# Routing scratch into PSUM and the end of softplus to GpSimd in a two-layer attention, scan and expert kernel

**Profile.** How to read it: one execution, slowest core, us unless ns; L and a number is a source line. 1 busy time by engine, 2 the same in 40 slices (tenths; PEclk the granted TensorE clock), 3 DMA queues, 4 the chain that set the end, 5 groups by cost and what they waited for, 6 DMA issues and landing times.

```text
span 968.1 us, 15221 instructions
## 1 busy us (share of the span) xinstructions
PE 782.5 (81%) x4404; PEld 551.6 (57%) x4404; DVE 808.3 (83%) x1499; ACT 591.6 (61%) x1230; POOL 598.3 (62%) x564
## 2 busy tenths in 40 slices
PE   4999977868999899867899699867999767459972
PEld 2667645545676567545567477545677454237641
DVE  3253776999999999998999889988999889999772
ACT  2535654747586867657577857567577846366641
POOL 0000215759385948488577958478576968797673
PEclk9997987987999999978999899978999897659995
DMA  7800183212232332041233332042233432324641
GB/s 243 276 1 1 43 266 94 55 61 62 56 98 81 105 88 77 23 125 49 77 99 89 104 92 78 22 116 57 75 91 84 122 96 70 90 72 132 181 116 46
DMA packets 87155, 89.89 MB, mean 93 GB/s; under 512 B 9138, under 2 KB 60194, under 8 KB 86562
## 3 DMA queue, kind: packets, MB, share of 16 engines
q1 hardware_dynamic: 85026, 84.73, 31.0%
q0 software_dynamic: 2048, 4.20, 1.4%
HBM read 66.99 MB, written 21.91 MB: 92 GB/s over the span
## 4 chain that ended last, share of the span: by engine, by line
DVE 34%; PE 26%; issue 18%; POOL 14%; ACT 5%; SPq 2%; DMA 1%; DVEq 0%; POOLq 0%; ACTq 0%
DVE st L1454 10%; PE work L907 5%; POOL st L1636 5%; PE work L913 5%; DVE b_row L1443 3%; DVE acc L1312 3%; POOL y L1643 3%; DVE cv L1341 3%; DVE dbu L1443 2%; POOL xs_dram L1601 2%; POOL fe L1619 2%; PE work L821 2%; PE work L948 1%; PE work L1010 1%; PE work L938 1%
## 5 line engine op out<-in xcount | busy, mean ns | idle before, releaser
L1636 POOL TENSOR_TENSOR st<-st,Cs 128x512 f32<-128x512 f32 x249 | 317.1, 1282 | 163.8 <-DVE st L1454 139.1
L1051 ACT ACTIVATE dA<-delta,Aneg 128x512 f32<-128x512 f32 x256 | 176.6, 723 | 38.4 <-DVE st L1454 36.5
L1454 DVE TENSOR_TENSOR_SCAN st<-dA,dbu 128x512 f32<-128x512 f32 x128 | 154.9, 1210 | 10.2 <-ACT dA L1051 9.8
L907 PE MATMUL work<-xnT,w_w1a 128*128 128x512 f32 x256 | 139.5, 652 | 14.7 <-ACT hid L1051 12.4
L1454 DVE TENSOR_TENSOR_SCAN st<-dA,b_row 128x512 f32<-128x512 f32 x123 | 148.8, 1210 | 2.4 <-DVE acc L1312 1.5
L913 PEld LDWEIGHTS work<-w_w2a,hid 128*128 128x128 f32 x1024 | 132.5, 205 | 28.5 <-issue 10.5
L913 PE MATMUL work<-w_w2a,hid 128*128 128x128 f32 x1024 | 135.6, 290 | 8.7 <-DVEq L1368 7.9
L1643 POOL TENSOR_TENSOR y<-y,st 128x512 f32<-128x512 f32 x105 | 134.9, 1285 | 4.3
L1051 ACT ACTIVATE hid<-work,w_b1a 128x512 f32<-128x512 f32 x128 | 87.5, 689 | 75.4 <-PE work L907 70.9
L978 PE MATMUL yacc<-w_ident,st 128*128 128x128 f32 x448 | 78.2, 306 | 29.2 <-POOL st L1636 29.2
L1312 DVE SCALAR_TENSOR_TENSOR acc<-work,gates,acc 128x128 f32<-128x128 f32 x256 | 70.9, 340 | 34.6 <-PE work L913 34.4
(11 more groups left out here) (212 smaller groups left out, 1308.3 us busy)
## 6 DMA issues: line engine op xcount, KB each, us to landing
Cs<-c_dram SPq DMA_DIRECT2D x128, 256.0 KB, 3.4
hs<-w1f_dram SPq DMA_DIRECT2D x60, 258.0 KB, 3.0
xs_dram<-fe SPq DMA_DIRECT2D x34, 256.0 KB, 4.1
xs_in<-xs_dram SPq DMA_DIRECT2D x60, 64.0 KB
ys_dram<-ys SPq DMA_DIRECT2D x12, 256.0 KB, 3.7
w_w1f<-in_w1f_dram SPq DMA_DIRECT2D x1, 2064.0 KB, 7.8
w1f_dram<-w_w1f SPq DMA_DIRECT2D x1, 2064.0 KB, 7.3
x_in<-in_x_dram SPq DMA_DIRECT2D x8, 256.0 KB, 4.0
```

What stands on the lines that cost most here:

```text
L907: last = mm(w[:], W["w1a"][:, i * 128:(i + 1) * 128], xnT[:], start=True, stop=True)
L1051: return nc.scalar.activation(out, in_, func, **k)
L1454: V.tensor_tensor_scan(state(s), dA[:, s % DECAYS], (dbu0, rows_bank(n, b))[h][:], 0.0, ALU.mult, ALU.add).then_inc(sig["scan"], 1)
L1636: G.tensor_tensor(state(s), state(s), Cs[:, b.of(NS, n) % C_BUFS], ALU.mult).then_inc(sig["P"], 1)
```

**Old kernel.**

| | before |
|---|---|
| median of 3 runs | 970.54 us (968.39 to 974.35) |
| profiled execution, its own time | 969.87 us |
| its span in the trace | 968.1 us |
| VectorE (DVE) busy | 808.3 us, 83% |
| TensorE (PE) busy | 782.5 us, 81% |
| GpSimd (POOL) busy | 598.3 us, 62% |
| ScalarE (ACT) busy | 591.6 us, 61% |
| chain that ended last | DVE 34%, PE 26%, issue 18%, POOL 14%, ACT 5% |

**Reference program.**

```python
x = L0_attn_x                                     # 8 x 512 x 128
xn = layernorm(x)
s = attention(xn)                                 # diagonal masked out
g = silu(experts2of8(xn))                         # dense, 256 wide, gates from the top 2
x = x + s * g
xn = layernorm(x)
# selective scan (256 inner channels, 16 states)
h = rmsnorm(xn, norm_w)
xi, z = split(h @ in_proj_w.T)
xi = silu(causal_conv(xi))
dt, Bm, Cm = split(xi @ x_proj_w.T, [8, 24])
delta = softplus(dt @ dt_proj_w.T + dt_proj_b)
A = -exp(A_log)
state = state * exp(delta[t] * A) + delta[t] * Bm[t] * xi[t]   # for each t
y = sum(state * Cm[t]) + xi * D
s = (y * silu(z)) @ out_proj_w.T + xn
# one of eight experts for each token (512 wide)
expert = argmax(xn @ centroids.T)
alpha = sigmoid(sum(xn * centroids[expert]))
y = ys[expert]      # ys[e] = xn + relu(layernorm(xn)*gamma[e]+beta[e] @ W1[e].T + b1[e]) @ W2[e].T + b2[e]
g = silu(alpha * y + (1 - alpha) * xn)
x = x + s * g
```

**Patch.** The gates' and the routing's small tables (gt, gp, eq, oh2, more, endt, posr, upto and others) are no longer SBUF tensors but parts of the PSUM bank that the step's matmul wrote, beside its result; the bank is given back at the end of the step. The token's largest score is reduced twice, once into PSUM. Alpha's addition of one is an activation on ScalarE. In softplus, ScalarE writes 1 + exp(-|x|) into du in place of the bank, takes its Ln, and then subtracts one again; the three steps after it run on GpSimd, which adds a wait on du before hT is written. The delta banks are given back after Abs. Both clearings of the row buffers stand ahead of the program on SyncE's queue. The places, lags and some banks in ROWS, OWN and OWN_BANKS are other ones; of them the rows of the steps touched are shown.

```diff
@@ -60,329 +60,329 @@  (ROWS)
...
-    ("A", "gl", 0, 0.09322, 2, 0, 7, 0),
-    ("A", "gate", 0, 0.10736, 2, 0, 7, None),
-    ("H", "sc", 0, 0.55182, 6, 1, -3, 0),
-    ("H", "al", 0, 1.12131, 7, 3, 2, None),
-    ("H", "rk", 0, 0.63740, 3, 0, 2, 3),
-    ("H", "dl", 0, 0.71201, 2, -1, -2, 3),
-    ("H", "ln", 0, 0.81986, -1, -3, -3, None),
-    ("H", "dl", 1, 0.81688, -1, 5, -3, 2),
-    ("H", "du", 0, 0.86334, -2, 1, 0, None),
-    ("H", "du", 1, 0.86386, 3, 1, 0, None),
-    ("P", "save", 0, 0.01296, 1, 0, 0, None),
...
+    ("A", "gl", 0, 0.03257, 2, -1, 7, 3),
+    ("A", "gate", 0, 0.12518, 2, -3, 7, None),
+    ("H", "sc", 0, 0.53148, 2, 2, -3, 1),
+    ("H", "al", 0, 2.11981, 7, -2, 2, None),
+    ("H", "rk", 0, 0.61856, 3, 2, 2, 3),
+    ("H", "dl", 0, 0.71959, 1, -1, -2, 2),
+    ("H", "ln", 0, 0.76131, 1, -3, -3, None),
+    ("H", "dl", 1, 0.75157, 0, 5, -3, 2),
+    ("H", "du", 0, 0.90567, -2, 1, -1, None),
+    ("H", "du", 1, 0.86868, 3, 1, 1, None),
+    ("P", "save", 0, -0.89748, 1, 0, 0, None),
...
@@ -537,11 +537,7 @@
         cv = sb("cv", [128, NH, T])
         gm = sb("gm", [128, NT])
         gr = sb("gr", [128, NT])
-        gt = sb("gt", [128, NT, E])
-        gp = sb("gp", [128, NT, E])
-        eq = sb("eq", [128, NT, E])
         oh1 = sb("oh1", [128, NT, E])
-        oh2 = sb("oh2", [128, NT, E])
         gates = sb("gates", [128, NT, E])
         hid = sb("hid", [128, 4, T])
         acc = sb("acc", [128, NT, D])
@@ -568,18 +564,11 @@
         alpha = sb("alpha", [128, 4, NT])
         ohr = sb("ohr", [128, 2, NT, E])
         ohb = sb("ohb", [128, 2, NT, E], BF16)
-        more = sb("more", [128, E, ROOM])
         ntile = sb("ntile", [128, E])
-        endt = sb("endt", [128, E])
         ones8 = sb("ones8", [128, E])
-        posr = sb("posr", [128, 2 * NT, E])
         posf = sb("posf", [128, 2, NT])
         pos = sb("pos", [128, 2, NT], U32)
-        moved = sb("moved", [128, 2, NT])
-        shift8 = sb("shift8", [128, E])
         gpos = sb("gpos", [128, 2, 2, NT], U32)
-        upto = sb("upto", [1, ST, E])
-        texf = sb("texf", [1, ST])
         skip = sb("skip", [1, ST])
         texp = sb("texp", [1, 2, ST], I32)
         slot = sb("slot", [1, 2, ST], I32)
@@ -611,7 +600,7 @@
         sig = {n: sem(n) for n in (
             "x_in0", "x_in1", "mean0", "rstd0", "xn0", "smax", "g_in", "g_exp", "gates", "gT", "hot",
-            "ab", "e_out", "e_one", "sp", "du0", "du1", "a_exp", "alpha", "r0", "r1", "siluF_e",
+            "e_out", "e_one", "sp", "du0", "du1", "a_exp", "a_first", "alpha", "r0", "r1", "siluF_e",
             "g1", "B_in", "dA", "dBu", "scan", "P", "y_sum0", "yt", "y_sum1", "y0", "y1", "yo", "opx", "s1", "ot", "out")}
 
         ys_out = (sig["ys_out0"], sig["ys_out1"])
@@ -761,7 +750,6 @@
                     sp.wait_ge(prep_dve, 3)
                     sp.dma_start(w1f_dram.rearrange("(e d) k -> d e k", e=E), W["w1f"][:].rearrange("p (e k) -> p e k", e=E)
                                  ).then_inc(sig["w1f_out"], 16)
-                    clear_rows(1)
 
             def clear_rows(p):
 
@@ -779,6 +767,7 @@
 
             sp.wait_ge(prep_dve, 1)
             clear_rows(0)
+            clear_rows(1)
             for g, step, n in program("sp"):
                 do(g, step, Batch(n))
             sp.wait_ge(sig["out"], 16 * NB)
@@ -1071,7 +1060,9 @@
                     go(xnT[:], w[:], ACT.Copy).then_inc(fr, 1)
                 elif name == "gl":
                     act.wait_ge(sig["g_in"], b.of(1, 1))
-                    go(gp[:], gt[:], ACT.Exp).then_inc(sig["g_exp"], 1)
+                    w = bank(g, step, b)
+                    n = NT * E
+                    go(w[:, 5 * n:6 * n], w[:, n:2 * n], ACT.Exp).then_inc(sig["g_exp"], 1)
                 elif name == "q":
                     filled(act, g, step, b)
                     go(qT, w[:], ACT.Identity, bias=bqs[:], scale=1.0 / D).then_inc(fr, 1)
@@ -1099,6 +1090,7 @@
                     go(tiles(bank(g, ("m", E - 1), b)[:]), acc[:], ACT.Tanh).then_inc(sig["siluA_e"], 1)
                 elif name == "hT":
                     filled(act, g, step, b)
+                    since(act, sig["du1"], b.of(1))
                     go(hT, w[:], ACT.Copy).then_inc(fr, 1)
                 elif name == "xn":
                     act.wait_ge(sig["rstd0"], b.of(1, 1))
@@ -1143,22 +1135,29 @@
                     last.then_inc(sig["bc_mid"], 1)
                 elif name == "sc":
                     act.wait_ge(sig["hot"], b.of(1, 1))
-                    go(alpha[:, b.n % 4], am[:], ACT.Exp, scale=-1.0).then_inc(sig["a_exp"], 1)
+                    p = alpha[:, b.n % 4]
+                    go(p, am[:], ACT.Exp, scale=-1.0).then_inc(sig["a_first"], 1)
+                    act.wait_ge(sig["a_first"], b.of(1, 1))
+                    go(p, p, ACT.Identity, bias=1.0).then_inc(sig["a_exp"], 1)
                 elif name == "dl":
 
                     filled(act, g, step, b)
                     if i == 1:
                         filled(act, g, ("sc", 0), b)
                     go(rl[:, i], w[:], ACT.Relu, bias=W["dtb"][:, i:i + 1])
-                    go(ab[:, i], w[:], ACT.Abs, bias=W["dtb"][:, i:i + 1]).then_inc(sig["ab"], 1)
-                    act.wait_ge(sig["ab"], b.of(NH, i + 1))
+                    go(ab[:, i], w[:], ACT.Abs, bias=W["dtb"][:, i:i + 1]).then_inc(free_of(g, step, b), 1)
+                    emptied(act, g, step, b)
                     go(ab[:, i], ab[:, i], ACT.Exp, scale=-1.0).then_inc(sig["e_out"], 1)
                     act.wait_ge(sig["e_out"], b.of(NH, i + 1))
-                    go(w[:], ab[:, i], ACT.Identity, bias=1.0).then_inc(sig["e_one"], 1)
+                    if b.n > 1:
+                        filled(act, "C", ("op", 0), b + -2)
+                    go(du[:, par, i], ab[:, i], ACT.Identity, bias=1.0).then_inc(sig["e_one"], 1)
                 elif name == "ln":
                     for h in range(NH):
                         act.wait_ge(sig["e_one"], b.of(NH, h + 1))
-                        go(cv[:, h], bank(g, ("dl", h), b)[:], ACT.Ln).then_inc(sig["sp"], 1)
+                        go(cv[:, h], du[:, par, h], ACT.Ln)
+                    for h in range(NH):
+                        go(du[:, par, h], du[:, par, h], ACT.Identity, bias=-1.0).then_inc(sig["sp"], 1)
 
             def f_step(g, step, b):
                 name, i = step
@@ -1253,11 +1252,14 @@
 
             def first_max(g, p, m, e, hot):
 
-                lk(g, V.tensor_reduce(m[:], p[:], AX.X, ALU.max))
-                lk(g, V.tensor_tensor(e[:], p[:], spread8(m[:]), ALU.is_equal))
-                lk(g, V.tensor_tensor(e[:], e[:], tiles8(W["first"]), ALU.mult))
-                lk(g, V.tensor_reduce(gr[:], e[:], AX.X, ALU.max))
-                lk(g, V.tensor_tensor(hot[:], e[:], spread8(gr[:]), ALU.is_equal))
+                lk(g, V.tensor_reduce(m, p, AX.X, ALU.max))
+                lk(g, V.tensor_tensor(e, p, spread8(m), ALU.is_equal))
+                lk(g, V.tensor_tensor(e, e, tiles8(W["first"]), ALU.mult))
+                lk(g, V.tensor_reduce(gr[:], e, AX.X, ALU.max))
+                lk(g, V.tensor_tensor(hot, e, spread8(gr[:]), ALU.is_equal))
+
+            def beside(w, k):
+                return w[:, k * NT * E:(k + 1) * NT * E].rearrange("p (i e) -> p i e", e=E)
 
             def tiles8(t):
                 return t[:].rearrange("p (i e) -> p i e", e=E)
@@ -1279,28 +1281,31 @@
                     V.tensor_reduce(nmax[:, i:i + 1], w[:], AX.X, ALU.max, negate=True).then_inc(sig["smax"], 1)
                 elif name == "gl":
                     filled(dve, g, step, b)
-                    wl = w[:, 0:NT * E].rearrange("p (i e) -> p i e", e=E)
-                    lk(g, V.tensor_reduce(gm[:], wl, AX.X, ALU.max))
-                    V.tensor_tensor(gt[:], wl, spread8(gm[:]), ALU.subtract).then_inc(sig["g_in"], 1)
+                    gt = beside(w, 1)
+                    lk(g, V.tensor_reduce(gm[:], beside(w, 0), AX.X, ALU.max))
+                    V.tensor_tensor(gt, beside(w, 0), spread8(gm[:]), ALU.subtract).then_inc(sig["g_in"], 1)
+                elif name == "gate":
+
+                    w = bank(g, ("gl", 0), b)
+                    gt, eq, oh2, gp = (beside(w, k) for k in (1, 2, 3, 5))
+                    total = w[:, 6 * NT * E:6 * NT * E + NT]
+                    dve.wait_ge(sig["g_exp"], b.of(1, 1))
                     dve.wait_ge(sig["g_in"], b.of(1, 1))
-                    dve.sem_inc(fr, 1)
-                elif name == "gate":
-
-                    dve.wait_ge(sig["g_exp"], b.of(1, 1))
-                    emptied(dve, g, ("gl", 0), b)
-                    lk(g, V.scalar_tensor_tensor(eq[:], gt[:], 0.0, tiles8(W["first"]), ALU.is_equal, ALU.mult))
-                    lk(g, V.tensor_reduce(gr[:], eq[:], AX.X, ALU.max))
-                    lk(g, V.tensor_tensor(oh1[:], eq[:], spread8(gr[:]), ALU.is_equal))
```

(122 more changed lines are left out.)

**Outcome.** The kernel now needs 5.2% less time.

| | before | after |
|---|---|---|
| median of 4 runs each | 972.44 us (968.39 to 974.75) | 921.40 us (919.54 to 922.10) |
| ratio, 95% interval | | 0.9476 (0.9437 to 0.9516) |
| VectorE busy | 808.3 us | 752.4 us |
| GpSimd busy | 598.3 us | 658.0 us |
| ScalarE busy | 591.6 us | 598.1 us |

A forecast was written before the change was run, and what follows sets the result against it. The prediction took VectorE to lead, with TensorE close behind. About 63 us leave VectorE; nearly half is given back to waits for TensorE and bursts on GpSimd, so 34 us remain: 936 us, range 908 to 968.

The forecast's parts named there:

- 63 us off VectorE: On VectorE, softplus' steps and slow small operations leave or shorten, less some 2 us of added reductions: about 63 of 808 us.
- nearly half given back: Of the 63 us, nearly half is lost to waits for TensorE and to bursts on GpSimd; 34 us remain.
- That VectorE paces the kernel: Where the change acts VectorE leads, busy 94.7 of 100 us from 300 to 400, with TensorE close behind at 89.1.
- That GpSimd has room for 61 us: GpSimd, busy 70.0 and 81.7 of 100 us in two windows, can take 48 softplus operations of 1.27 us, 61 us.
- strongest way to a slower kernel: Longer softplus chain and GpSimd pace the scan, a third of 61 us on the path, new TensorE waits: near 985 us; slower 0.11.
- The longer hold of the gates' PSUM bank: The gates' PSUM bank is held longer, the delta banks much shorter; no time was put on either.
- Softplus' 33 us: Softplus' three steps leave VectorE: 48 operations of about 0.69 us, 33 us in all.
- The small operations: With one operand in PSUM, VectorE's slow small operations take about 0.19 us: 6.5 us saved on w_first's product, 5.4 on ohr.
- the 13 us estimated for similar ones: On VectorE, operations similar to the slow small ones also get shorter, saving about 13 us, an estimate.
- The early clearing of rows: The earlier clearing of rows falls where the scan hasn't begun and should cost nothing.

**Why the time came out inside the forecast, and which steps of it were wrong.**

The forecast was 936 us in a range of 908 to 968, as 63 us off VectorE less nearly half given back. The kernel took 921.40 us against 972.44, a ratio of 0.9476 (0.9437 to 0.9516).

**The main cause.** The gain needs the relief of VectorE and the new places (the changed kernel's order of work, with its lags and PSUM banks) together. With the whole change at the old places, those of the kernel before, VectorE was relieved nearly as much (757.3 us busy, 752.4 in the changed kernel, 808.3 before), and the kernel took 1022.29 us, 50 us more than before. Even with GpSimd's three softplus steps left out there, so that the relief cost GpSimd nothing, it took 958.71 us, only 1.6% less than before. At the new places the same omission gave 917.04 us, and the changed kernel takes 921.40. The new places do three things: they hide GpSimd's added 61 us (64 us of cost at the old places, about 4 at the new, where the intervals overlap), they keep TensorE from waiting for the PSUM banks that the change holds longer (28.5 us over the run at the old places, no such wait at the new), and they turn VectorE's freed time into time of the kernel. The gain lies in the first 24 of a batch's 32 scans, 637.6 us before and 576.5 after over the eight batches; the last eight together got longer, from 172.9 to 182.8 us.

**That VectorE paces the kernel** was the first step. It is true of the changed kernel: with the small tables put back in SBUF and alpha's addition back on VectorE, VectorE was busy 30.0 us longer and the kernel took 942.22 us, 20.8 more; with 32.9 us of statistics that nobody uses put on VectorE where softplus had stood it took 944.98 us, 23.6 more. Of the kernel before it was true for part of a batch only, though VectorE was busy 94.7 of 100 us in mid run: a batch's scans have ends and middles, and the hundred-microsecond windows averaged over them. In the first 24 scans VectorE led (585.6 of 637.6 us busy over the eight batches), and there relief went with shorter scans at the old places too: in the run without GpSimd's three steps VectorE was busy 23.2 us less in them, and they took 17.6 us less. In the last four scans of a batch GpSimd was the full engine already before: 99.5 of 101.8 us over the seven batches that have a next one, with VectorE at 88.7. Softplus' steps had stood there: in the same run VectorE was busy 26.0 us less in these scans, and they took 2.6 us less. This is that stretch of the fourth batch as a window of the trace before, with GpSimd busy 14.66 of 15.17 us (its bounds and length in us, then busy us and instructions of PE, PEld, DVE, ACT and POOL, the granted clock, the DMA share and GB/s):

```profile
539.81:554.98 15.17, 11.20 (x60) 7.83 (x58) 12.92 (x21) 11.19 (x24) 14.66 (x16) 0.91 0.32 90
```

**That GpSimd has room for 61 us** was read from its mean load, 70 to 82 of 100 us. The size was right (59.7 us), the reading was not: at the old places the added operations stand at the end of a batch, where it had none. There the last four scans of one batch took 21.81 us with them and 14.66 us without, and TensorE waited 69.2 us over the run for states that GpSimd had still to multiply, against 29.2 us in the kernel before and 3.3 us in the changed one. The forecast had this as its strongest way to a slower kernel, near 985 us, with a third of the 61 us on the path. At the old places it happened and cost all of it; softplus moved alone took 1033.65 us. The new places, which the forecast named only as a risk, are what prevented it. So that the time fell into the range is in part luck: the forecast gave the new places no gain, and without them the same change lies 54 us above the range.

**The longer hold of the gates' PSUM bank** stood in the forecast without a price. At the old places it has one. With only the small tables moved to PSUM and alpha's addition to ScalarE, VectorE was busy 21 us less and the kernel took 967.80 us, 5 less than before on that chip: TensorE waited 28.7 us for the banks of the gates and the routing (0.5 before), 8.0 us of it ahead of the first scan, which started 7.9 us later. How much of the other 20.7 us lay on the path is not shown. In the changed kernel, at other places and banks, this wait is gone.

**The 63 us off VectorE** came to 55.9. Softplus' 33 us went in full. The small operations fell as forecast to about 0.19 us, and the 13 us estimated for similar ones came to about 16 by their groups, but 9.3 us came back in an operation that the forecast left out: the cast of ohr into ohb, SBUF to SBUF, went from 1.5 to 10.8 us in all.

**Nearly half given back** was too much. The two additions at the new places cost 0.7 to 0.8 of VectorE's added busy time (20.8 of 30.0 us and 23.6 of 29.7), so about a quarter is given back. If the two add up (that was not run), 921.4 + 20.8 + 23.6 = 965.8 us is an estimate for the new places with VectorE's old load, and about 7 us of the 51 are the places' own.

**The early clearing of rows** was forecast to cost nothing. No run isolates it; the first scan starts at 131.3 us in place of 127.3, and whether the clearing has a part in that stays open.

What stays open is which of the moved places, lags and banks matter most. Moving du alone a few steps ahead at the old places (1022.95 us) and moving two other things off the batch's end (1020.85 us) both changed nothing: the first turned a wait for du into a wait for state buffers, the second set up a wait of ScalarE for gathered rows. TensorE's mean granted clock moved too (0.893 of full speed before, 0.868 with the change at the old places, 0.917 in the changed kernel), and no run parts it from the rest.

**What to carry to other kernels.**

Before work goes to an engine with a low mean load, read that engine's load in the stretch where the work must run: here 62% over the span was 97% in the last four scans of a batch (14.66 of 15.17 us), and 61 us of added work cost 64 us. A full engine is a warning and not yet the limit: in the changed kernel GpSimd was busy 78.0 of 80.8 us in the last four scans of seven batches, and leaving its three steps out (57.5 of 80.3 us) did not shorten them. Price what a change holds longer as well, here a shared PSUM bank. Work moved between in-order engines and the order around it are one change; at the old order the same code was 5% slower, at the new one 5% faster. And to ask what an engine's time is worth, fill its freed time with operations that nobody waits for; here 32.9 us of them cost 24 us.

**What the runs showed of the hardware.**

Small VectorE operations with two inputs in SBUF, and a cast from SBUF to SBUF, were held in these traces until the operation in progress on GpSimd ended. All runs of one line, as shortest, median and longest ns, in the kernel before:

```profile
L1260 DVE TENSOR_TENSOR ohr<-eq,gr x8: 191/964/970, 99.3 to 827.4; 128x32 f32<-128x32 f32 x8
```

The shortest, 191 ns, is the first batch's at 99.3 us, when GpSimd was idle (from 74.9 to 111.7 us). Two of the held ones and GpSimd's operations beside them, in the timeline of the kernel before (start us, duration us):

```profile
825.78 1.27 POOL L1636 TENSOR_TENSOR st<-st,Cs 128x512 f32<-128x512 f32 x1 [0.50 <-DVE st L1454]
...
825.98 1.12 DVE L1258 TENSOR_TENSOR eq<-eq,w_first 128x32 f32<-128x32 f32 x1
...
827.01 1.26 POOL L1643 TENSOR_TENSOR y<-y,st 128x512 f32<-128x512 f32 x1
...
827.36 0.97 DVE L1260 TENSOR_TENSOR ohr<-eq,gr 128x32 f32<-128x32 f32 x1
```

Each ends 0.05 us after GpSimd's: 825.98 + 1.12 = 827.10 against 825.78 + 1.27 = 827.05, and 828.33 against 828.27. In the kernel after, the comparison into ohr has an operand in PSUM and takes 191 ns, and the cast behind it, which has not, is held in its place:

```profile
781.46 0.94 POOL L1635 DMA_INDIRECT fe<-ys_dram,gpos  x1 [0.30 <-issue]
...
781.82 1.92 DVE L1375 CAST ohb<-ohr 128x32 bf16<-128x32 f32 x1
...
782.41 1.28 POOL L1652 TENSOR_TENSOR st<-st,Cs 128x512 f32<-128x512 f32 x1
```

It starts under a gather of GpSimd's, is not let in when that ends at 782.40 us, and ends at 783.74, 0.05 us after the product that GpSimd started at 782.41. So the wait is not a property of the operation: it moves to the next such form behind. The Trainium skill, GPSIMD Engine Reference, section "Key points", says that GpSimd shares its SBUF interfaces with VectorE, with contention for VectorE's instructions in a two-port mode or with two SBUF inputs. The trace agrees for the two-input forms: they are held, and the same comparison with one input in PSUM is not. The cast has one input; that it ran in a two-port mode is not shown here. What the trace shows beside that is the size, up to 1.9 us for an operation of 0.18 us.

The three steps of softplus took 0.69 us each on VectorE and 1.27 us on GpSimd. The Trainium skill, GPSIMD Engine Reference, in its introduction, puts VectorE at roughly twice GpSimd's speed on elementwise work. The trace agrees nearly, with 1.8.
